# Two LSTM layers on one core: the x and bias products of the gates cut into narrower column pieces

## The chip, the cores and the metric

One core of a Trainium2 chip runs the whole program. The metric is the device time of one execution in microseconds. Before the change it is 7680.65 us (median of two runs, 7680.17 and 7681.12).

## The reference, cut to what matters

The input `x` is `[4, 1024, 512]` (batch, time, features); every layer adds its result to `x`. Layers 1 and 3 are LSTMs, layer 0 is a sparsifying mask and layer 2 a gated scan; neither of these is touched.

```python
def lstm(x, h0, Wx, Wh, b):            # Wx, Wh: [512, 2048]; gates i, f, o, g of 512 units
    xW = einsum('ntd,dg->ntg', x, Wx) + b
    c = 0
    for t in range(1024):
        a = xW[:, t] + h @ Wh
        i, f, o = sigmoid(a[:, :512]), sigmoid(a[:, 512:1024]), sigmoid(a[:, 1024:1536])
        g = tanh(a[:, 1536:])
        c = f * c + i * g
        h = o * tanh(c)                # h is the output of the step
x = x + L0(x); x = x + lstm1(x); x = x + L2(x); x = x + lstm3(x)
```

## The kernel before, in words

`lstm` (line 262) is run twice: with prefix `p_` for layer 1, where the front of layer 2 is computed beside it, and with prefix `q_` for layer 3 alone. Each is a loop of 128 rounds of U = 8 time steps, written out once per loop and turned 128 times (`p_`: 4 rounds in a first loop, then 124 in a second whose body has the layer 2 work; `q_`: one loop of 128).

The 2048 gate columns are split twice. A **half** (`first`, `second`) owns half of the units, with 8 blocks of Q = 32 columns for each column tile: GA * Q = 256 columns. Within a half the TensorE array is used as NJ = 4 column tiles j of 32 output partitions each: tile j writes partitions 32j to 32j+31 of one PSUM bank (`half.banks[buf]`, tiles PA and PB), with its own 256 moving columns. All 16-bit operands are split in a high and a low part, so `k` (4 chunks of 128 features) and `part` (2) give eight products for each half.

Three kinds of product accumulate in that bank. `bias_product` (line 450) starts the group: 4 matmuls of 256 columns, one for each j, with a constant stationary operand. `x_product` (line 455) adds x @ Wx for V = 4 time steps at once (stationary operand of 32 columns: 4 steps x 2 parts x 4 batches): 4 matmuls of 256 columns for each of the 16 entries of `x_order`. `h_product` (line 461) adds h @ Wh for the step at hand; its stationary operand is 8 to 32 columns wide. There are two buffers of banks; the x products of the next four steps go into the other buffer (`1 - v`) while this one's steps run.

The order on TensorE is written out by hand in `a_round` (line 511), for each of 8 steps:

- wait for `h_a` (the first half of h), then 16 h products for the first half (PA) and 12 for the second (PB); wait for `h_b`; 16 more for PA, which release VectorE (`gates_a`), and 20 more for PB (`gates_b`): 64 matmuls;
- in steps 0 and 4 of a round the two bias products of the other buffer (lines 527 to 530): 8 matmuls;
- four entries of `x_order` (line 531): 16 matmuls;
- in the second loop of `p_`, in steps 0 to 4, 3, 3, 2, 2 and 2 products of layer 2's front (tile Z, line 543, fp32, 128 columns, two matmuls each).

Every matmul is preceded by its own weight load (rows on PEld). VectorE transposes the banks (line 701), adds the two parts (706), multiplies (709, 712) and forms the new h (719, 722, 727); ScalarE does the tanh and sigmoid calls (593 to 604). The `low_h` of the first half (line 727) increments `h_a`, which the next step's first matmul awaits. After the last x product of every fourth step `xw` is incremented; GpSimd waits for it before it overwrites XH (line 435).

Of the kernel before, what the change touches and what calls it, by code (L numbers as in the profile page):

```python
# [23 lines left out]
Q = 32  # L24
NJ = P // Q
# [13 lines left out]
NF = NC // 2  # L39
# [10 lines left out]
GA = NG // 2  # L50
# [211 lines left out]
def lstm(nc, m, tag, x_all, weights, wh, b, wh_there, front=None):  # L262
# [9 lines left out]
    with ExitStack() as ctx:  # L272
# [12 lines left out]
        XH = sbt("XH", [P, 2, NC, Q], F16)  # L285
        ONES = sbt("ONES", [P, Q], BF16)
        BR = sbt("BR", [P, NJ, NG * Q], BF16)
# [44 lines left out]
        wx_sb, stage, w16, wx16, junk = weights  # L332
# [114 lines left out]
        def _(pe):  # L447
            half_cols = lambda half: slice(half.at * Q, (half.at + GA) * Q)

            def bias_product(half, buf):  # L450
                for j in range(NJ):
                    nc.tensor.matmul(half.banks[buf][Q * j:Q * (j + 1), 0:GA * Q], ONES[:], BR[:, j, half_cols(half)],
                                     start=True, stop=False, skip_group_check=True)

            def x_product(half, buf, k, part):
                for j in range(NJ):
                    last = nc.tensor.matmul(half.banks[buf][Q * j:Q * (j + 1), 0:GA * Q], XH[:, buf, k, :],
                                            wx16[:, k, part, j, half_cols(half)], start=False, stop=False, skip_group_check=True)
                return last

            def h_product(half, buf, u, k, part):
# [25 lines left out]
            pe.wait_ge(s["biasp"], 16 * 3 * NJ)  # L487
            pe.wait_ge(s["ones"], 2)
            bias_product(first, 0)
            bias_product(second, 0)  # L490
            wh_arrived(pe)
            pe.wait_ge(s["dbl"], NC)
            pe.wait_ge(s["cond"], 1)
            for k in range(NC):
                for half in (first, second):
                    for j in range(NJ):
                        last = nc.tensor.matmul(half.banks[0][Q * j:Q * j + B, 0:GA * Q], CS[:, k, :],
                                                tile_cols(stage, k, j, half.at, half.at + GA),
                                                start=False, stop=False, skip_group_check=True)
# [4 lines left out]
            for half, k, part in x_order:  # L504
                last = x_product(half, 0, k, part)
# [5 lines left out]
            def a_round(r, c=None, block=None):  # L511
                for v in range(2):
                    for u in range(V):
# [13 lines left out]
                        if u == 0:  # L527
                            pe.wait_ge(s["xh"], pe.snap(r * 2 + (v + 2)))
                            bias_product(first, 1 - v)
                            bias_product(second, 1 - v)  # L530
                        for half, k, part in x_order[4 * u:4 * u + 4]:
                            last = x_product(half, 1 - v, k, part)
# [524 lines left out]
```

## Time and profile before

| | |
|---|---|
| time, median of 2 runs | 7680.65 us |
| time of the profiled execution | 7678.06 us |
| its span, first to last instruction | 7676.2 us |
| mean granted TensorE clock | 0.968 |
| busy: PE, PEld, DVE, ACT, POOL | 5491.6, 4395.3, 5640.0, 2259.0, 839.1 us |
| matmuls, weight loads | 171584, 171584 |

PE is TensorE's matmuls, PEld its weight loads, DVE VectorE, ACT ScalarE, POOL GpSimd; L457 is line 457 of the kernel. The engines' busy times add up to more than the span, as they work side by side. The record of a matmul runs to a modelled end, well after the array can take the next one, so rows of matmuls overlap. A time in square brackets is how long the engine had been idle before the row, and behind the arrow stands what released it.

### The profile page before, as it was taken

How to read it: one execution, taken by the hardware profiler on the slowest of the kernel's cores; microseconds unless marked ns; L12 is line 12 of the kernel's file. 1: busy time of each engine (PE TensorE's matmuls, PEld its weight loads, DVE VectorE, ACT ScalarE, POOL GpSimd, SP SyncE). 2: the span in 40 equal slices, each digit the busy share in tenths (PEclk: the TensorE clock that was granted, in tenths of full speed). 3: DMA queues.
4: the chain of work that ended last, by engine and by line, in shares of the span. 5: the costliest groups of instructions: out<-in, count | busy, mean ns of one | idle time of the engine just before them, and what ended most of it. 6: DMA issues, size and time to landing. Idle time of an engine off the chain costs nothing. (4 is left out here: it accounts for less than half of the span.)

```text
span 7676.2 us, 410562 instructions
## 1 busy us (share of the span) xinstructions
PE 5491.6 (72%) x171584; PEld 4395.3 (57%) x171584; DVE 5640.0 (73%) x36084; ACT 2259.0 (29%) x12975; POOL 839.1 (11%) x2144
## 2 busy tenths in 40 slices
PE   1688888888888888888804677676767676767776
PEld 1466666666666666666603555555555555555555
DVE  7777777777777777777797676767676767677676
ACT  4422222222222222222233222222222222222222
POOL 5100000000000000000022000000000000000000
PEclk5899999999999999999958999999999999999999
DMA  2011111111111111111120000000000000000001
GB/s 92 18 34 33 33 33 34 33 33 30 33 34 33 33 33 34 33 32 31 67 80 12 0 0 0 0 0 0 0 0 0 0 0 0 0 0 0 0 0 44
DMA packets 263706, 167.33 MB, mean 22 GB/s; under 512 B 14193, under 2 KB 252913, under 8 KB 262641
## 3 DMA queue, kind: packets, MB, share of 16 engines
q1 hardware_dynamic: 263664, 166.82, 7.1%
q8 instruction: 21, 0.34, 0.0%
q14 instruction: 21, 0.16, 0.0%
HBM read 44.60 MB, written 24.64 MB: 9 GB/s over the span
## 5 line engine op out<-in xcount | busy, mean ns | idle before, releaser
L464 PE MATMUL q_PA<-scratch,q_H 128*8 128x256 f16 (+1 forms) x32768 | 1257.8, 274 | 1058.8 <-DVE q_H L727 1058.8
L464 PE MATMUL p_PA<-scratch,p_H 128*8 128x256 f16 (+1 forms) x32768 | 1258.1, 274 | 637.6 <-DVE p_H L727 635.0
L464 PEld LDWEIGHTS q_PA<-scratch,q_H 128*8 128x8 f16 (+1 forms) x32768 | 646.9, 90 | 1487.6 <-DVE q_H L727 1346.6
L464 PE MATMUL p_PB<-scratch,p_H 128*8 128x256 f16 (+1 forms) x32768 | 1250.2, 273 | 0.0
L464 PE MATMUL q_PB<-scratch,q_H 128*8 128x256 f16 (+1 forms) x32768 | 1249.6, 273 | 0.0
L464 PEld LDWEIGHTS p_PA<-scratch,p_H 128*8 128x8 f16 (+1 forms) x32768 | 647.1, 90 | 1010.0 <-DVE p_H L727 866.7
L701 DVE STREAM_TRANSPOSE q_GT<-q_PA 128x192 f32<-128x192 f32 (+1 forms) x2048 | 526.4, 296 | 743.1 <-PE q_PA L464 743.1
L701 DVE STREAM_TRANSPOSE p_GT<-p_PA 128x192 f32<-128x192 f32 (+1 forms) x2048 | 518.6, 292 | 499.9 <-PE p_PA L464 481.1
L464 PEld LDWEIGHTS p_PB<-scratch,p_H 128*8 128x8 f16 (+1 forms) x32768 | 834.4, 92 | 60.4
L464 PEld LDWEIGHTS q_PB<-scratch,q_H 128*8 128x8 f16 (+1 forms) x32768 | 833.7, 92 | 60.6
L593 ACT ACTIVATE q_GBA<-q_PREA 128x24 f32<-128x24 f32 x1024 | 194.7, 190 | 1885.3 <-DVE q_PREA L706 1885.3
L593 ACT ACTIVATE p_GBA<-p_PREA 128x24 f32<-128x24 f32 x1024 | 194.7, 190 | 1807.9 <-DVE p_PREA L706 1807.9
L701 DVE STREAM_TRANSPOSE p_GT<-p_PB 128x192 f32<-128x192 f32 (+1 forms) x2048 | 640.1, 313 | 0.5 <-PE p_PB L464 0.5
L701 DVE STREAM_TRANSPOSE q_GT<-q_PB 128x192 f32<-128x192 f32 (+1 forms) x2048 | 640.2, 313 | 0.0
L543 PE MATMUL p_Z<-xa,xb 128*128 x2976 | 496.7, 296 | 0.0
L543 PEld LDWEIGHTS p_Z<-xa,xb 128*128 128x128 f32 x2976 | 378.6, 190 | 131.0 <-issue 131.0
L442 POOL TENSOR_TENSOR xa<-xa,p_HH 128x64 f32 x256 | 81.9, 320 | 3182.0 <-DVE p_H L727 3182.0
L442 POOL TENSOR_TENSOR xb<-xb,q_HH 128x64 f32 x256 | 81.7, 319 | 3136.7 <-DVE q_H L727 3136.7
L706 DVE TENSOR_TENSOR q_PREA<-q_GT 128x24 f32<-128x24 f32 (+1 forms) x2048 | 357.4, 175 | 34.9
L706 DVE TENSOR_TENSOR p_PREA<-p_GT 128x24 f32<-128x24 f32 (+1 forms) x2048 | 357.4, 175 | 34.9
L727 DVE SCALAR_TENSOR_TENSOR p_H<-p_HH,p_H 128x8 f16<-128x8 f32 x2048 | 341.7, 167 | 35.5
L727 DVE SCALAR_TENSOR_TENSOR q_H<-q_HH,q_H 128x8 f16<-128x8 f32 x2048 | 341.5, 167 | 35.5
(243 smaller groups left out, 9471.0 us busy)
## 6 DMA issues: line engine op xcount, KB each, us to landing
xb<-scratch SPq DMA_DIRECT2D x372, 256.0 KB, 2.9
kept<-p_NORM SPq DMA_DIRECT2D x124, 128.0 KB, 1.9
scratch<-in_x_dram SPq DMA_DIRECT2D x8, 1024.0 KB, 5.4
out_dram<-xa SPq DMA_DIRECT2D x16, 512.0 KB, 6.5
scratch<-kept SPq DMA_DIRECT2D x4, 1984.0 KB, 7.7
xb<-kept SPq DMA_DIRECT2D x3, 1984.0 KB, 21.3
xb<-in_L_cond_Wx_dram SPq DMA_DIRECT2D x8, 384.0 KB, 7.0
xb<-in_L_cond_Wh_dram SPq DMA_DIRECT2D x8, 384.0 KB, 7.2
```

The source lines that it names most:

```text
L442: nc.gpsimd.tensor_tensor(here, here, HH[:, v].rearrange("p u (c b) -> p c u b", b=B), ALU.add).then_inc(s["xadd"], 1)
L464: last = nc.tensor.matmul(half.banks[buf][Q * j:Q * j + rows, 0:GA * Q], H[:, u, k, 0:rows], w16[:, part, k, j, half_cols(half)], start=False,
L543: last = nc.tensor.matmul(Z[:, w * AB:(w + 1) * AB], front.chunk(w)[:, k, :], xt[:, k, bass.ds(block * AB - AB, AB)], start=(k == 0), stop ...
L593: nc.scalar.activation(first.tanhs, first.pre_gif.rearrange("p (n m) -> p n m", n=3), ACT.Tanh, scale=half_scale).then_inc(s["g_a"], 1)
L701: return nc.vector.transpose(GT[:, lo:hi, :].rearrange("p g n -> p (g n)"), half.banks[v][:, (lo - half.at) * Q:(hi - half.at) * Q])
L706: return nc.vector.tensor_tensor(by_unit(dst), GT[:, lo:hi, at:at + B], GT[:, lo:hi, at + B:at + 2 * B], ALU.add)
L727: return nc.vector.scalar_tensor_tensor(nxt[:, :, B:2 * B], by_unit(HH[:, v, u, half.cols]), H_SCALE, nxt[:, :, 0:B], ALU.mult, ALU.subtract)
```

## The change

`bias_product` issues, for each half, four groups of 64 columns in place of one of 256. Only the first group of a half carries `start=True`, which opens the bank; the other three write their own columns with `start=False`. `x_product` issues two groups for each entry of `x_order`: 192 and 64 columns for `part == 0`, 128 and 128 for `part == 1`. In both, the column pieces are the outer loop and the four column tiles j the inner one. Operands, order of the products, semaphores and all other engines stay as they are.

```diff
             def bias_product(half, buf):
-                for j in range(NJ):
-                    nc.tensor.matmul(half.banks[buf][Q * j:Q * (j + 1), 0:GA * Q], ONES[:], BR[:, j, half_cols(half)],
-                                     start=True, stop=False, skip_group_check=True)
+                for n in range(GA // 2):
+                    for j in range(NJ):
+                        nc.tensor.matmul(half.banks[buf][Q * j:Q * (j + 1), n * 2 * Q:(n + 1) * 2 * Q], ONES[:],
+                                         BR[:, j, half.at * Q + n * 2 * Q:half.at * Q + (n + 1) * 2 * Q],
+                                         start=(n == 0), stop=False, skip_group_check=True)

             def x_product(half, buf, k, part):
-                for j in range(NJ):
-                    last = nc.tensor.matmul(half.banks[buf][Q * j:Q * (j + 1), 0:GA * Q], XH[:, buf, k, :],
-                                            wx16[:, k, part, j, half_cols(half)], start=False, stop=False, skip_group_check=True)
+                for lo, hi in ((0, 3 * NF * Q), (3 * NF * Q, GA * Q)) if part == 0 else ((0, NF * 2 * Q), (NF * 2 * Q, GA * Q)):
+                    for j in range(NJ):
+                        last = nc.tensor.matmul(half.banks[buf][Q * j:Q * (j + 1), lo:hi], XH[:, buf, k, :],
+                                                wx16[:, k, part, j, half.at * Q + lo:half.at * Q + hi],
+                                                start=False, stop=False, skip_group_check=True)
                 return last
```

## Rows read from the trace of the kernel before

**Rows 1.** Busy time by stretch: loop of `p_`, loop of `q_` (length, engines, clock, DMA)

```profile
core 0: us, PE busy (x) PEld busy (x) DVE busy (x) ACT busy (x) POOL busy (x), PEclk, DMA share, GB/s
266.00:3833.00 3567.00, 2930.27 (x86654) 2353.48 (x86650) 2714.86 (x18209) 1050.28 (x6496) 310.96 (x1022) 1.00 0.11 33
...
4120.00:7660.00 3540.00, 2481.31 (x83772) 1977.49 (x83765) 2477.05 (x17367) 951.72 (x6136) 312.83 (x1021) 1.00 0.00 1
```

**Rows 2.** Waits of PE (us in total, times, longest)

```profile
PE q_PA L464 <- DVE q_H L727: 1058.8, 1023, 1.1
PE p_PA L464 <- DVE p_H L727: 635.0, 1022, 1.1
```

**Rows 3.** Timeline, a step of `q_` without bias (start, us, engine, what)

```profile
5001.88 0.61 PE L457 MATMUL q_PB<-xa,q_XH 128*32 128x256 f16 x16
...
5003.35 0.17 DVE L727 SCALAR_TENSOR_TENSOR q_H<-q_HH,q_H 128x8 f16<-128x8 f32 x1
...
5003.57 0.62 PE L464 MATMUL q_PA<-scratch,q_H 128*32 128x256 f16 x16 [1.08 <-DVE q_H L727]
```

**Rows 4.** Timeline of PE, a step of `q_` with bias products

```profile
5008.77 0.28 PE L452 MATMUL q_PA<-q_BR,q_ONES 128*32 128x256 bf16 x4
...
5008.99 0.61 PE L457 MATMUL q_PA<-xa,q_XH 128*32 128x256 f16 x16
5010.45 0.61 PE L464 MATMUL q_PA<-scratch,q_H 128*16 128x256 f16 x16 [0.86 <-DVE q_H L727]
...
5024.33 0.61 PE L464 MATMUL q_PA<-scratch,q_H 128*16 128x256 f16 x16 [0.97 <-DVE q_H L727]
```

**Rows 5.** Timeline of PE, one round of `p_` beside layer 2's products

```profile
2009.20 0.61 PE L457 MATMUL p_PA<-xb,p_XH 128*32 128x256 f16 x16
2009.74 0.94 PE L543 MATMUL p_Z<-xa,xb 128*128 x6
2010.95 0.61 PE L464 MATMUL p_PA<-scratch,p_H 128*16 128x256 f16 x16 [0.28 <-DVE p_H L727]
...
2014.39 0.62 PE L464 MATMUL p_PA<-scratch,p_H 128*24 128x256 f16 x16 [0.21 <-DVE p_H L727]
...
2017.84 0.62 PE L464 MATMUL p_PA<-scratch,p_H 128*32 128x256 f16 x16 [0.43 <-DVE p_H L727]
...
2021.28 0.61 PE L464 MATMUL p_PA<-scratch,p_H 128*8 128x256 f16 x16 [0.43 <-DVE p_H L727]
...
2024.72 0.61 PE L464 MATMUL p_PA<-scratch,p_H 128*16 128x256 f16 x16 [0.22 <-DVE p_H L727]
...
2028.16 0.62 PE L464 MATMUL p_PA<-scratch,p_H 128*24 128x256 f16 x16 [1.08 <-DVE p_H L727]
```

**Rows 6.** Groups by form: matmuls and weight loads (count, busy us, mean ns, idle before)

```profile
L543 PE MATMUL p_Z<-xa,xb 128*128 x2976 | 496.7, 296 | 0.0
...
L543 PEld LDWEIGHTS p_Z<-xa,xb 128*128 128x128 f32 x2976 | 378.6, 190 | 131.0 <-issue 131.0
...
L457 PE MATMUL p_PB<-xb,p_XH 128*32 128x256 f16 x8224 | 313.9, 273 | 0.0
...
L457 PEld LDWEIGHTS p_PB<-xb,p_XH 128*32 128x32 f16 x8224 | 220.7, 97 | 5.4
...
L464 PEld LDWEIGHTS p_PB<-scratch,p_H 128*8 128x8 f16 x8192 | 198.8, 87 | 25.2
```

**Rows 7.** Timeline of PE: x products ahead of `q_`'s loop

```profile
4105.28 1.90 PE L457 MATMUL q_PA<-xa,q_XH 128*32 128x256 f16 x32 [9.37 <-issue]
4106.93 1.84 PE L457 MATMUL q_PB<-xa,q_XH 128*32 128x256 f16 x32
```

**Rows 8.** Busy time of the x products ahead of `q_`'s loop (PEclk is the granted clock)

```profile
4105.20:4108.50 3.30, 3.22 (x64) 2.82 (x68) 0.06 (x2) 0.00 (x0) 0.00 (x0) 0.50 0.02 5
```

**Rows 9.** DMA queues, 360 to 400 us: first round of `p_`'s second loop (packets, MB, share)

```profile
q8 instruction: 6, 0.10, 1.1%
```

**Rows 10.** DMA queues, 4140 to 7640 us: `q_`'s loop after its first round

```profile
DMA packets 0, 0.00 MB, mean 0 GB/s; under 512 B 0, under 2 KB 0, under 8 KB 0
```

## The prediction

> **What bounds the kernel now.** I read first the table of stretches, then the waits of TensorE, then its order of time in one step of each kind, and last the groups by form and the DMA queues. The two LSTM loops are 3567 and 3540 us of a span of 7676.2, and the granted clock in both is 1.00, the level of 2.4 GHz [rows 1]; what the change touches outside them is a few matmuls ahead of each loop. A step takes 3.44 us (from the matmuls of 2024.72 to those of 2028.16 [rows 5]; 8 steps, 128 rounds, two layers: 7.05 ms). In each step TensorE stops once, ahead of its first h product, and waits for VectorE's low half of the new h: 1058.8 us in `q_` and 635.0 us in `p_`, once in nearly each of the 1024 steps of a layer [rows 2]. In the order of time, the x products start at 5001.88, have ended by 5002.49, TensorE is idle for 1.08 us, and the next h product starts 0.05 us after VectorE's L727 has ended [rows 3]. So the loop of dependence (h products, transposes, gates, new h, h products) sets the step, and bias and x products, which are issued behind the last h product of a step, lie in the stretch in which TensorE waits. The question is how much of that stretch the change can fill before the next h product is late.
>
> **How much room there is.** It differs from step to step, since layer 2's products lie in it too. To the idle time of a row I add 0.164 us: a matmul's record is 0.273 us [rows 6], but the next group of four follows 0.11 us later (sixteen in 0.61 and four in 0.28 us: 0.33 for three groups [rows 4]), so the array can take new work 0.164 us before the recorded end. This gives the room:
> - `q_`, six steps of a round without bias: 1.08 + 0.164 = 1.24 us [rows 3]; its two steps with bias: 0.86 and 0.97, so 1.02 and 1.13 us [rows 4]. The four rounds of `p_`'s first loop hold the same products, and I take them as these.
> - `p_`, other 124 rounds, steps 0 to 4, in the order of the rows: 0.28, 0.21, 0.43, 0.43 and 0.22, so 0.44, 0.37, 0.59, 0.59 and 0.38 us; steps 5 to 7: 1.24 us [rows 5]. Steps 0 and 4 have the bias products.
>
> **The change part by part.** An x entry now has 8 matmuls in place of 4, each with its weight load: 32 a step in place of 16. A pair of bias products has 32 in place of 8. A round issues 8 x 16 + 2 x 24 = 176 more matmuls and as many loads; the columns streamed are the same. No matmul narrower than 256 columns in a 16-bit type is in this trace, so the price of one is bounded from both sides.
>
> From below: cost by columns alone. A group of four tiles with 256 columns takes 0.11 us at clock 1.00, and 256 columns at 2.4 GHz are 0.107 us, so the tiles stream side by side with some 0.003 us lost for each group. At clock 0.50 [rows 8] the x products ahead of the loop take (4106.93 - 4105.28) / 8 = 0.21 us for a group [rows 7]. The time of a group thus doubles with half the clock: at 256 columns it is the stream that binds, and what is fixed is small. Then an x entry costs one extra 0.003 us, four of them 0.012 us a step, and the bias pair 6 x 0.003 = 0.018 us. The least room is 0.37 us, and with bias 0.38: all is hidden, and the sum is 0. Below nothing it can't go by much: the work in the stretch is off the path, so even a free x product would only lengthen TensorE's wait.
>
> From above: a narrow group costs as much as a wide one, 0.11 us, because something other than the columns sets the pace (the rivals have its causes and its sum).
>
> Which end? Three rows speak for the lower one. Four matmuls of a group and their four loads are recorded in 0.28 us where a single one takes 0.273 [rows 4, 6]: TensorE starts eight instructions in about 0.01 us. A first group after the wait, with loads that could not be made ahead, costs no more than 0.01 us extra: sixteen matmuls in 0.62 us, against 0.61 for sixteen whose loads had been made behind other work [rows 3]. And layer 2's fp32 pairs start about (0.94 - 0.296) / 5 = 0.13 us apart though one load is recorded at 0.190 [rows 5, 6], so a load's record is longer than what it costs the stream. I take the lower end, and keep the upper for the range.
>
> Nothing else moves. No wait is added. Waiting instructions stay where they were; behind the first h product of a step only TensorE's own products queue, and VectorE waits for these. `xw` comes later by the lengthening of one x group; GpSimd then overwrites XH only after four further steps' h. Layer 2's products start later by the same, inside the room counted above, and ScalarE reads Z only at the end of step 4. No DMA is issued by TensorE or moved. The bias and x products ahead of the loops grow by about 16 x 0.003 x 2 us, under 0.2 us for both layers: nothing.
>
> Sum against the profiled execution: 7678.06 + 0 = 7678.06 us. That execution was 2.6 us below the median of the runs, so I forecast the median to stay: 7681 us.
>
> **The rivals.** *A floor under each narrow group (slower).* One cause is the load: it is recorded at 0.097 us for 32 columns and 0.087 for 8 [rows 6], and a stream of 128 or 64 columns, 0.053 or 0.027 us, no longer covers that if the next group must await its end. Another is the supply of instructions: TensorE is never shown to take more than four pairs in 0.11 us for long. With 0.11 us a group, an x step gains 4 groups, 0.44 us, and a bias pair 6, 0.66. In `p_` step 0 then overruns its room by 1.10 - 0.44 = 0.66, step 1 by 0.07, step 4 by 1.10 - 0.38 = 0.72, the others by nothing: 1.45 x 124 = 180 us. In `q_` and the first four rounds of `p_`, one bias step in each round overruns by 0.08: 132 x 0.08 = 10 us. Sum 190 us: 7871, 2.5% slower. With 0.097 us a group (the load's record), x gains 0.34 and bias 0.56: step 0 overruns by 0.45, step 4 by 0.51, and 0.96 x 124 is 119 us: 7800, 1.5%. It decides from the point at which a bias step's 16 groups no longer fit: 0.66 + 0.38 = 1.04 us, 0.065 us a group. For it: no row shows a faster pace held over many groups. Against it: the three rows above.
>
> The Trainium skill states such a floor ("TensorE: Matmul & The Clock Gate", section "Wait — 56ns, not 53.3ns?"): start to start of two matmuls never falls below about 25 ns, however few the columns. Read as a floor for each matmul of a group of four it gives 0.10 us a group and, by the same sums, about 131 us. The rows of four starts within 0.01 us speak against that reading; read for each column tile by itself it never binds here.
>
> *The instructions no longer stay in TensorE's buffer (slower).* In the first round of `p_`'s second loop the queue of TensorE's instructions brings 6 packets, and in `q_`, after its first round, none comes in 3500 us [rows 9, 10]: a loop of 8 x 160 + 32 = 1312 matmuls and loads (1360 with layer 2's) is read once and then turned in place. The change makes it 1664 and 1712, a quarter more, seven or eight packets. If it then no longer fits, at least one packet has to come at each turn. One takes 0.011 x 16 x 40 / 6 = 1.17 us [rows 9]. It would begin at the turn of the round, where TensorE's room is 1.24 us, but its way to the buffer comes on top; between 0 and all of the 1.17 us shows. If only `p_`'s longer loop is hit: 124 x 0 to 1.17 = 0 to 145 us, middle 73 us: 7754, 1.0% slower. For it: the loop grows by 26% and the capacity is in no row. Against it: 1312 were held without a single later packet.
>
> The Trainium skill bears on this ("Runtime: NRT & Kernel Launch", section "Instruction fetch mechanics"): TensorE holds 2048 instructions, in blocks of 256, and a taken branch to a block that is not held stalls. By it 1712 fit as a count, but they can lie across eight blocks, which leaves no spare one for what is read ahead.
>
> *Faster.* It would need a shorter loop of dependence. Nothing in it is touched, and the clock in both loops has no level to rise to [rows 1]. I see no mechanism; 3 in 100 for what I overlook.
>
> **How the numbers follow.** No change (7681, within 10 us): 0.55. Floor under each group, fully or in part (7700 to 7871): 0.23, of which a little over half beyond 2%. Instruction buffer (7681 to 7826, or more with `q_` too): 0.19, some 0.04 beyond 2%. Faster: 0.03, hardly by 2%. Two per cent, 154 us, is about what a measurement of this kernel can tell from no change. So slower 0.17, within 0.81, faster 0.02. The range runs from 7672 to 7815: it leaves out gains and the upper end of the floor, together less than 2 in 10; the likeliest case alone would be 7672 to 7690.
>
> **What would show it.** If right: L457's rows have 192, 128 and 64 columns; the wait for L727 keeps 8 times a round and about its length, shorter by at most 0.03 us; steps stay at 3.44 us, and four starts of a 64-column group follow the last four by about 0.03 us. If the floor holds: groups 0.065 us or more apart, the idle time ahead of L464 at 0 after `p_`'s steps 0 and 4 and VectorE's wait at L701 for PA longer there. If the buffer is too small: packets of the instruction queue all along `p_`, and a gap on TensorE at the turn of each round. A shorter step anywhere would make the whole reading wrong.

## The result, and the profile after

The changed kernel takes 8551.08 us (8546.26 and 8555.9), against 7680.65: 1.1134 times as long, 95% interval 1.1110 to 1.1158. Forecast was no change, 7681 us, with a range up to 7815. The profiled execution took 8555.9 us, its span is 8554.1 us, 877.9 more than before.

The waits of TensorE after the change (engine, line, what was waited for: us in total, times, longest); these answer to [rows 2]:

```profile
PE q_PA L468 <- DVE q_H L731: 1036.6, 1023, 1.1
PE p_PA L468 <- issue: 771.3, 246, 4.1
PE p_PA L468 <- DVE p_H L731: 446.3, 776, 1.1
```

In `q_` hardly anything has moved: 1058.8 us of waiting became 1036.6, 0.022 us less for each step. In `p_` there is a wait that was not there: 246 times TensorE is held up by "issue", that is by nothing that the profile shows as a releaser. With it TensorE waits 1217.6 us ahead of the h products of `p_`, 582.6 more than the 635.0 of before.

Where these waits lie is told by the timeline of PE at the end of one round of `p_` (rows answering to [rows 5]; start, us, what, and in brackets the idle time ahead):

```profile
1997.71 0.62 PE L460 MATMUL p_PB<-xb,p_XH 128*32 128x192 f16 x32
...
2002.20 0.37 PE L468 MATMUL p_PA<-scratch,p_H 128*8 128x256 f16 x1 [3.87 <-issue]
2005.26 1.02 PE L468 MATMUL p_PA<-scratch,p_H 128*8 128x256 f16 x15 [2.69 <-issue]
...
2011.34 0.61 PE L468 MATMUL p_PA<-scratch,p_H 128*16 128x256 f16 x16
...
2014.77 0.62 PE L468 MATMUL p_PA<-scratch,p_H 128*24 128x256 f16 x16 [0.20 <-DVE p_H L731]
```

The last x products of the round end in time and are as short as ever (32 matmuls in 0.62 us, where 16 wide ones took 0.61). Then the loop turns, and for 3.87 us nothing runs; one single matmul gets through; then again nothing for 2.69 us. And the first step of the new round takes 6.08 us (2005.26 to 2011.34); this round is one of the slower ones, the median of the 123 is 5.25 us. Before the change the same step begins here, in the timeline of the kernel before, and ends at 2010.95 [rows 5], 3.71 us later:

```profile
2007.24 0.61 PE L464 MATMUL p_PA<-scratch,p_H 128*8 128x256 f16 x16 [1.07 <-DVE p_H L727]
```

The busy times of the same stretches after the change show why (columns as in [rows 1]; the 1.00, 0.50 or 0.53 is the granted clock):

```profile
1999.20:2002.20 3.00, 0.00 (x0) 0.00 (x1) 1.50 (x9) 0.20 (x2) 1.23 (x4) 0.75 0.09 29
2002.20:2005.26 3.06, 0.37 (x2) 0.08 (x3) 0.00 (x0) 0.00 (x0) 0.00 (x0) 0.50 0.09 25
2005.26:2011.34 6.08, 6.08 (x134) 4.61 (x135) 2.46 (x17) 0.91 (x6) 0.00 (x0) 0.53 0.02 5
2011.34:2014.77 3.43, 3.23 (x103) 2.79 (x102) 1.97 (x14) 0.74 (x5) 0.00 (x0) 1.00 0.00 0
```

TensorE has stood idle, its granted clock is at the lower level of 1.2 GHz (0.50), and the first step of the round runs at it for the most part (0.53).

What was being waited for is in the rows of the turn itself: the branch instruction of the second loop of `p_` (line 350), of the loop around it that counts fours of rounds (349), and of `q_` (344), with the shortest, median and longest duration in ns. First the kernel before, then the changed one:

```profile
L350 PEldq COMPARE_BRANCH  x124: 76/207/237, 387.7 to 3818.0; - x124
L344 PEldq COMPARE_BRANCH  x128: 76/208/232, 4134.3 to 7645.2; - x128
```

```profile
L350 PEldq COMPARE_BRANCH  x124: 79/3467/3932, 388.3 to 4695.9; - x124
L349 PEldq COMPARE_BRANCH  x31: 76/3531/3811, 493.1 to 4696.1; - x31
L344 PEldq COMPARE_BRANCH  x128: 76/208/247, 5012.4 to 8524.0; - x128
```

At the median the branch took 207 ns and takes 3467 ns, in `p_` alone. The DMA queue of TensorE's instructions has the reason. First the changed kernel's whole span (packets, MB, share of 16 engines):

```profile
q8 instruction: 1133, 18.56, 0.9%
```

Then its one round from 1990 to 2024.6 us:

```profile
q8 instruction: 9, 0.15, 1.8%
```

The loop no longer stays in TensorE's instruction buffer: 9 packets of 16 KB come in every round, where in the kernel before one reading was enough [rows 9, 10]. Of the 1133 packets, 26 are the first reading of the program (6811 instructions of TensorE, 26 full blocks of 256; the kernel before has 5403 and 21 packets) and 9 x 123 the rest. Counted in the program, this loop has 1729 instructions of TensorE (1377 before), with 93 turns of its own and 30 of the loop around it. The Trainium skill ("Runtime: NRT & Kernel Launch", section "Instruction fetch mechanics") gives blocks of 256 instructions and room for 2048, eight blocks; the packets' 16 KB agree. Only a register instruction, one load and one matmul run between the two stalls of a turn. From this I infer that the loop began 3 instructions ahead of the end of a block, so that 3 + 1726 instructions lie across 1 + 7 blocks; the places in the experiments are counted from there.

The sum, in means over all rounds of this timeline and of the one before: at a turn TensorE is idle for 3.57 us ahead of the first matmul (1.08 before); 3.05 us more pass until the second stall is over; and from there the step takes 5.36 us (3.79 before). 2.49 + 3.05 + 1.57 = 7.11 us a turn, and 123 turns make 875 of the 877.9.

### The profile page after: what moved, and what is told of

Same layout as the page of the kernel before. It is cut to its first block and busy times, and to the rows that moved or that the text cites. A ratio compares the mean times of both kernels' runs of the same rounds, so it can differ in the third digit from the quotient of the medians.

```text
span 8554.1 us, 501026 instructions
## 1 busy us (share of the span) xinstructions
PE 5807.0 (68%) x216816; PEld 4824.2 (56%) x216816; DVE 5648.0 (66%) x36084; ACT 2263.9 (26%) x12975; POOL 840.1 (10%) x2144
## 3 DMA queue, kind: packets, MB, share of 16 engines
q8 instruction: 1133, 18.56, 0.9%
## 5 line engine op out<-in xcount | busy, mean ns | idle before, releaser
L468 PE MATMUL p_PA<-scratch,p_H 128*8 128x256 f16 (+1 forms) x32768 | 1432.2, 290 | 1220.1 <-issue 771.3
L468 PE MATMUL q_PA<-scratch,q_H 128*8 128x256 f16 (+1 forms) x32768 | 1258.3, 274 | 1036.6 <-DVE q_H L731 1036.6
L468 PEld LDWEIGHTS p_PA<-scratch,p_H 128*8 128x8 f16 (+1 forms) x32768 | 721.2, 94 | 1600.4 <-issue 828.3
L468 PE MATMUL p_PB<-scratch,p_H 128*8 128x256 f16 (+1 forms) x32768 | 1400.8, 289 | 0.0
L468 PEld LDWEIGHTS p_PB<-scratch,p_H 128*8 128x8 f16 (+1 forms) x32768 | 904.5, 97 | 120.5
L731 DVE SCALAR_TENSOR_TENSOR q_H<-q_HH,q_H 128x8 f16<-128x8 f32 x2048 | 342.0, 167 | 35.5
L731 DVE SCALAR_TENSOR_TENSOR p_H<-p_HH,p_H 128x8 f16<-128x8 f32 x2048 | 341.7, 167 | 35.5
```

What stands on the lines that cost most here:

```text
L468: last = nc.tensor.matmul(half.banks[buf][Q * j:Q * j + rows, 0:GA * Q], H[:, u, k, 0:rows], w16[:, part, k, j, half_cols(half)], start=False,
L731: return nc.vector.scalar_tensor_tensor(nxt[:, :, B:2 * B], by_unit(HH[:, v, u, half.cols]), H_SCALE, nxt[:, :, 0:B], ALU.mult, ALU.subtract)
```

## The experiments

The theory, called *blocks*: what counts is across how many blocks a loop lies. Up to seven are read once and stay. Eight and the one that is read ahead are nine, one more than there is room for, and then all come anew in every round. Its rivals: *narrow* (the narrow matmuls, or the groups without a start flag, cost the time), *size* (1729 instructions are too many wherever they lie) and *transfers* (layer 2's DMA in `p_` is to blame, as `q_` with 1676 instructions is fine).

**Four more matmuls.** The changed kernel with useless work ahead of the loop: the first bias group is written once more, and then overwritten by the bias products.

```diff
+            for _ in range(1 if front else 0):
+                for j in range(NJ):
+                    nc.tensor.matmul(first.banks[0][Q * j:Q * (j + 1), 0:2 * Q], ONES[:], BR[:, j, 0:2 * Q],
+                                     start=True, stop=False, skip_group_check=True)
             bias_product(first, 0)
             bias_product(second, 0)
```

> The changed kernel with four more bias matmuls (with their loads 8 instructions) ahead of layer 1's first loop; the loops are the same to the instruction. Theory (blocks): TensorE's instructions come in blocks of 256, eight are held, one is read ahead; the second loop of p_ (1729 instructions) began 3 instructions ahead of the end of a block and lay across 8 blocks, now it begins 5 into one and lies across 7, so no packet comes after its first round. The first loop now ends 2 instructions into an eighth block, and its 3 turns cost about 6 us each: 7681 + 18 = 7699 us (7685 to 7710). Rival narrow (the narrow matmuls or their start flags cost the time): 8551 us. Rival size (1729 instructions are too many wherever they lie): 8551. Rival transfers (layer 2's DMA in p_ delays or evicts the code): 8551.

Measured 7682.37 us, 1.0004 of the kernel before (0.9994 to 1.0014). Eight instructions, run once, take back the 870 us, and the branch of the second loop is short again:

```profile
L350 PEldq COMPARE_BRANCH  x124: 76/207/247, 399.1 to 3830.9; - x124
```

*Narrow*, *size* and *transfers* each forecast 8551, as the loop, its matmuls and layer 2's transfers are the same; they fall. The time is a little below the forecast range of 7685 to 7710, as the 18 us for the first loop were not all there: its turns (line 347, four branches) took

```profile
L347 PEldq COMPARE_BRANCH  x4: 79/2606/5042, 278.0 to 371.5; - x4
```

so in this execution two of its three turns stalled and one did not (18 further packets, two times nine); the runs spread from 7677.63 to 7694.25.

**Only the x products, only the bias products.** `bias_product`, then `x_product`, as in the kernel before.

> Only the x products are split, the bias products stay at 256 columns: 128 of a round's 176 extra matmuls. Blocks: the second loop of p_ has 1633 instructions and begins 109 into a block, so it lies across 7: 7681 us (7675 to 7690), no packets after the first round. Rival narrow: the cost is shared out by extra matmuls, 128 of 176: 7681 + 630 = 8310; if it sits in the bias products alone, 7681. Rival size: 7681 if the limit lies between 1633 and 1729. Rival transfers: packets in p_, above 8000.

> Only the bias products are split: 48 of a round's 176 extra matmuls. Blocks: 1473 instructions across 7 blocks: 7681 us (7675 to 7690). Rival narrow: 48 of 176, 7681 + 240 = 7920; if it sits in the bias products (three of four groups without a start flag), 8551. Rival size: 7681.

Measured 7679.40 us, ratio 1.0001 (0.9991 to 1.0010), and 7678.22 us, ratio 0.9998 (0.9989 to 1.0008). Each part alone costs nothing; a price per matmul high enough for 870 us would have shown in them. The cost of the two isn't a sum of theirs.

The experiments from here on are one execution each; the 25 executions of the kernel before that stand beside the three so far lie between 7676.59 and 7681.15 us.

**Only the x products, and the loop moved.** As the first of these two, with 64 instructions of the same useless bias group ahead (`range(8 if front else 0)`).

> Only the x products split, as before, and 64 instructions of further bias matmuls ahead of layer 1's first loop. Blocks: the second loop of p_ (1633 instructions) now begins 173 into a block and lies across 8: packets come in every round, 9 each, and each turn stalls twice, the second time shorter than in the changed kernel since the first block has 83 instructions in place of 3; about 6 us x 124 = 740: 8420 us (8200 to 8600). Rival narrow and rival size: the time of the same kernel without the 64 instructions.

Measured 8312.57 us, against 7679.40 with the loop where it was. So the split x products alone cost 633 us once their loop lies across eight blocks; the full change wasn't needed. The 740 us forecast were too many, since not every turn stalled: the queue brought

```profile
q8 instruction: 934, 15.30, 0.9%
```

934 packets, and (934 - 25) / 9 is 101 turns of 123 (25 is the count with the loop where it was); 633 us are 6.3 us for each of them, a little over the 6 assumed.

**`q_` moved.** The kernel with four more matmuls, and 64 further instructions ahead of the loop of `q_` (`range(1 if front else 8)`).

> The kernel with four more matmuls, and ahead of the loop of q_ alone 64 further instructions of bias matmuls. Blocks: the loop of q_ (1676 instructions, no layer 2 work, no transfers beside it) now begins 145 into a block and lies across 8, so it fetches 9 packets in every round as p_ did; a turn costs about 4.9 us (3.7 at the turn, up to 0.3 at the next block, 1 at the lower clock) x 127 = 620: 8305 us (8200 to 8400), all of it in q_. Rival size (1676 fits): 7682. Rival transfers (only beside layer 2's DMA): 7682, or a turn that costs far less.

Measured 8371.05 us, with 7668.83 for the kernel before beside it. The 702 us are 5.5 for each of 127 turns, a little over the 4.9 forecast. `q_` has no other transfers at all, so *transfers* falls here by itself. TensorE's waits and the branches of `q_` (344) and `p_` (350):

```profile
PE q_PA L468 <- issue: 562.5, 127, 4.8
```

```profile
L344 PEldq COMPARE_BRANCH  x128: 79/4573/4993, 4131.8 to 8339.3; - x128
...
L350 PEldq COMPARE_BRANCH  x124: 76/207/233, 389.2 to 3815.5; - x124
```

It is the reverse of the changed kernel: `q_` stalls and `p_` does not, with the loops themselves untouched.

**`p_` moved far.** `range(16 if front else 8)`: 128 instructions ahead of `p_`, 64 ahead of `q_`.

> The changed kernel with 128 more instructions of bias matmuls ahead of layer 1's first loop and 64 ahead of the loop of q_. Blocks: the second loop of p_ begins 125 into a block and lies across 8, with 131 instructions in its first block in place of 3, so the second stall of a turn goes and the first stays: about 4.7 us x 124 = 583, and 3 turns of the first loop (8 blocks) at 6 us: 8280 us (8180 to 8380); q_ lies across 7 and is as before. Were it enough that the loop begins later: 7682.

Measured 8314.12 us (7668.83 beside it). More work ahead doesn't heal; the place does. Nor is it the place of the loop's start by itself: counted in the programs, the loop of the kernel with only the bias products split begins 125 into a block too, but has 1473 instructions, lies across seven, and doesn't stall. 645 us are 5.1 us for each of 126 turns, where the changed kernel pays 7.1: with 131 instructions left in the block of the loop's start the second stall is all but gone, and the turn itself is longer. The waits and the branch:

```profile
PE p_PA L468 <- issue: 543.6, 139, 5.0
```

```profile
L350 PEldq COMPARE_BRANCH  x124: 83/4130/5019, 410.1 to 4460.0; - x124
```

**One matmul more, two matmuls more.** The same useless matmul, once and twice, ahead of `p_`: the loop begins 1 instruction ahead of the end of a block, then 1 into the next.

```diff
+            for n in range(1 if front else 0):      # 2 in the second
+                j = n % NJ
+                nc.tensor.matmul(first.banks[0][Q * j:Q * (j + 1), 0:2 * Q], ONES[:], BR[:, j, 0:2 * Q],
+                                 start=True, stop=False, skip_group_check=True)
```

> The changed kernel with one more bias matmul and its load (2 instructions) ahead of each layer 1 loop. Blocks: the second loop of p_ begins 1 instruction ahead of the end of a block in place of 3, still across 8 blocks: every turn stalls twice as in the changed kernel, 8551 us (8500 to 8600). Rival (the loop's place plays no part, any added work ahead heals it): 7682.

> The changed kernel with two more bias matmuls and their loads (4 instructions), one pair more than its neighbour. Blocks: the second loop of p_ begins 1 instruction into a block and lies across 7, the first loop ends 3 instructions ahead of an eighth: no packet after the first rounds, 7680 us (7670 to 7690). Rival (a place that costs gradually): as its neighbour, above 8400.

Measured 8570.78 and 7916.15 us (7678.19 for the kernel before). One matmul more or less is 655 us, so the edge lies within two instructions, where the end of a block was inferred. But 7916 is not 7680: the second expectation missed by 236 us, and its rival's "above 8400" too. The branches of the second kernel say what was forgotten:

```profile
L350 PEldq COMPARE_BRANCH  x124: 76/218/237, 389.9 to 4057.4; - x124
```

```profile
L349 PEldq COMPARE_BRANCH  x31: 76/3589/3862, 473.9 to 4057.6; - x31
```

The inner loop's turns are healed. The loop around it, turned every fourth round, begins two register moves earlier, still in the block before, and lies across eight. Its 30 turns cost 238 / 30 = 7.9 us each; with four matmuls it is past the edge as well.

**The end in the eighth block.** 68 instructions ahead of `p_` (`range(34 if front else 60)`, the 60 to keep `q_` across seven): only the last 2 of the loop's 1729 lie in the eighth block.

> The changed kernel with 68 instructions ahead of layer 1's first loop and 120 ahead of q_'s loop: the second loop of p_ lies across 8 blocks again, but only its last 2 instructions, the turn among them, lie in the eighth; the first loop lies across 8 with 62 in the last, and its 3 turns cost about 6 us each. Theory (nine): eight blocks are held, and what throws out the loop's first block is the reading ahead of a ninth on entry to the eighth, which here starts with the turn itself: some turns stall and some don't, time between 7720 and 8350, packets about 9 for each turn that stalls. Rival (seven are held beside the one read ahead, so the eighth itself throws the first out): all 124 turns stall, about 8350. Rival (the eighth never hurts as such): 7700.

Measured 7802.31 us, between the two ends. The packets, the branch of the first loop (347), and that of the second, which is short at the median and long at the most:

```profile
q8 instruction: 225, 3.69, 0.2%
```

```profile
L347 PEldq COMPARE_BRANCH  x4: 79/4166/4455, 278.7 to 378.3; - x4
L350 PEldq COMPARE_BRANCH  x124: 76/208/5053, 406.5 to 3941.8; - x124
```

The first reading of this program is 27 packets (6999 instructions), so (225 - 27) / 9 = 22 turns stalled: three in the first loop and 19 in the second, where 19 rounds begin with a wait of 4.6 to 5.0 us. Both rivals fall.

So the eighth block by itself doesn't throw out the first; what does is consistent with the reading ahead of a ninth, which here begins about with the turn. The runs taken together point the same way: the share of turns that stall goes with how many of the loop's instructions lie in the eighth block. With 2 it is 19 of 123 (and two of three in the first loop of the kernel with four more matmuls), with 14 it is 101 of 123 (only the x products, moved), and with 29 (`q_` moved), 62 (`p_` moved far) or 190 (the changed kernel) every turn. The reading ahead itself is not seen in a trace. Which single turns stall isn't settled: here all 19 are of the loop's own 93 turns, and none of the 30 of the loop around it, whose branch takes 220 ns at most. Nor is it shown in which order blocks are given up, only that nine packets come.

## Why the prediction was wrong, point by point

- *What bounds the kernel, and the room*: right. `q_` shows it after the change too: x and bias products in the stretch of waiting, the wait for L731 still there and shorter by 0.022 us a step in the mean, where at most 0.03 was forecast. Step by step it is 0.008 us without bias products and 0.061 with them (the wait ahead of the 256 steps behind these fell from 234.0 to 218.3 us), twice what was allowed, but inside the room.
- *The cost of narrow matmuls, from below*: right in that all of it is hidden. Both parts alone are within 0.1% of the kernel before, and so is the whole change with its loop moved. In `q_` (timeline of PE after the change, answering to [rows 4]) a bias pair of 32 takes hardly longer than the 8 did, 0.25 us to the start of the x products against 0.22:

```profile
6010.97 0.29 PE L453 MATMUL q_PA<-q_BR,q_ONES 128*32 128x64 bf16 x16
6011.09 0.31 PE L453 MATMUL q_PB<-q_BR,q_ONES 128*32 128x64 bf16 x16
6011.22 0.64 PE L460 MATMUL q_PA<-xa,q_XH 128*32 128x192 f16 x32
6012.77 0.61 PE L468 MATMUL q_PA<-scratch,q_H 128*16 128x256 f16 x16 [0.91 <-DVE q_H L731]
```

- *The floor under each group* (0.23): fell. Four 64-column groups follow each other in 0.12 us, 0.03 apart; the price of 190 us was nowhere.
- "Nothing else moves", and the sum 7678.06 + 0: this is the step that failed. What moved was the code: the longer loop came to lie across eight blocks, nine packets of instructions came in every round, and each turn cost 7.1 us where the sum has nothing. The instructions' way to TensorE was not a term of the sum but a rival with a chance of 0.19.
- *The instruction buffer*: the mechanism was this rival's, `p_`'s longer loop alone was hit as it supposed, and its sign in the profile (packets all along `p_`, a gap at the turn) was what came. Its size was off, 0 to 145 us against 870. It priced one packet, 1.17 us, for each turn. A turn costs 7.1 us: the branch is held for 3.5 us in place of 0.2, far longer than one packet's transfer, and even with the idle time of before taken off 2.5 us are left; the next block, 3 instructions on, costs another 3.05 us by itself; and the step behind, in good part at half the clock, 1.6 us.
- *The argument against it*, that 1312 instructions were held without a later packet, was about a loop across seven blocks at most, and said nothing of 1712 across eight. What it works out beside this from the Trainium skill ("Runtime: NRT & Kernel Launch", section "Instruction fetch mechanics"), that they can lie across eight blocks and leave no spare one, was what decided. The prediction asks neither where the loop begins in a block nor what the read-ahead then does, and a range to 7815 left the true price out.

## What to carry to other kernels

Count the instructions of a loop on each engine, not only their time: an instruction that is free on a waiting engine still takes a place in its buffer. Here a TensorE loop across seven blocks of 256 turned in 0.2 us, and one across eight cost 5 to 8 us for each turn that stalled. By blocks of 256, a loop of up to 1537 instructions (6 x 256 + 1) can't reach an eighth, and between that and 1792 it is a matter of where it begins; no run here has a loop above 1733. When a time jumps after a harmless edit, look at the instruction queue's packets and the duration of the branch before anything else, and move the loop by a few instructions, the loops around it too, as a test.

## What the runs showed of the hardware that was not expected

- A branch back to a block that is no longer there held TensorE's sequencer for 3.5 us (changed kernel) to 4.6 us (`q_` moved) at the median, against 0.207 us, though the DMA time of a packet is only about 1.8% x 16 x 34.6 us / 9 = 1.1 us.
- All nine packets come again in a round that stalls, not just the one or two that didn't fit. In the round shown, one lies in each of the two waits (1998.2 to 2002.3 and 2002.3 to 2005.4 us), and the other seven come one by one while TensorE runs, with no further wait for "issue".
- The gaps cost twice: in the round shown, after 3.87 and 2.69 us without work the granted clock was 0.50, and the step that took 3.71 us before took 6.08. In the mean of all rounds it took 5.36 us against 3.79.
- 64-column matmuls on four column tiles start about 0.12 us / 16 = 7.5 ns apart. The rule of 25 ns from start to start (the Trainium skill, "TensorE: Matmul & The Clock Gate", section "Wait — 56ns, not 53.3ns?") can hold for each column tile alone, 30 ns here, not for each matmul.
